# Two activation steps of the feed-forward layer moved ahead of the key copy on ScalarE

## The chip, the cores and the metric

The kernel runs on one core of a Trainium2 chip. Its metric is the device time of one execution in microseconds (us), lower is better. The engines of the core are TensorE (PE, whose weight loads the profile lists as PEld), VectorE (DVE), ScalarE (ACT), GpSimd (POOL) and SyncE (SP, which issues the DMAs here). Each engine works off its own list of instructions in order; semaphores order work between them.

## The reference

Eight sequences of 512 tokens with 256 features go through an attention-like layer with a recurrent state per head and then through a feed-forward layer whose output is turned into spike counts. Cut to what matters:

```python
# layer 1, per sequence b
q, k, v = split(layernorm(x) @ W_qkv.T)              # 16 heads of 16 features
k = (k - mean(k)) / sqrt(var(k) + 1e-5)              # over the 16 features of a head
# scan over the 512 tokens, a 16 x 16 state F per head
F   = retention * F + coef * outer(v_t, k_t)
y_t = (W_LTM + F) @ q_t
x   = x + layernorm(y @ W_o.T)
# layer 2
h   = square(relu(layernorm(x) @ W_fc.T))            # 256 -> 1024 features
y   = h @ W_proj.T                                   # 1024 -> 256
x   = x + layernorm(spike_count(y) / 5)              # five thresholds on y
```

## The kernel before

**Tiling.** A sequence b is one tile of work. The recurrence is unrolled over the value features: for each of 32 features (two halves of 16, one half covers 8 heads) VectorE makes one product `hebbian` (line 667, 128x512: the value row `vrep` times the normalised keys in PSUM bank `p_k`, into one of three banks `p_u`) and one prefix scan over the 512 tokens (`scan`, line 677). GpSimd multiplies each pair of scanned states by the queries (`read`, line 806), and TensorE sums them over features into bank `p_y` (`sums`, lines 318 and 323). The feed-forward layer has eight groups f = 0 to 7 of 128 hidden features: `up(b, f)` is six matmuls of 128x512 on TensorE into bank `p_c0` or `p_c1` in turn (line 375), `hidden(b, f)` on ScalarE is a ReLU from that bank into `hr` (line 521) and a square of it into `ht` (line 523), and `down` (line 348) multiplies `ht` by the second weight.

**Staging.** The program is written out by hand for each engine as `iteration(g, ...)` for g = 0 to 10, each with 16 slots s. In iteration g the recurrence of sequence g runs, together with the output projection, the residual and the beginning of the feed-forward layer of sequence g-1 (called b1), the rest of the feed-forward layer of sequence g-2 (b2), and the last norm of sequence g-3 (b3). The projections and norms of sequence g+1 (b) are made in it too. Flags say which of these exist: `now` (g < 8), `before` (1 <= g <= 8), `two_before` (2 <= g <= 9), `after` (g < 7). Nothing reorders the lists: the order of each engine's work is the order of the code.

**Key copy.** `norm_k(b, half)` on VectorE (line 659) writes the normalised keys `kf` of one half into SBUF. `copy_key(b, half)` on ScalarE (line 465, out `p_k`, in `kf`) brings them to the PSUM bank `p_k`, from which all 16 hebbian products of that half read. It waits for `k_done` (kf written) and for `hebb_done` of the last product of the half before, since there is one bank; the first hebbian of the half waits for it on `k_bank` (line 666). It happens at slot 0 and at slot 8 of each iteration.

**Around slot 0.** On TensorE slots 14 and 15 end with `up(b1, 0)`, `up(b1, 1)`, `up(b1, 2)`; slot 0 of the next iteration has `sums`, `project_v(g, 1)` (line 280, bank `p_a`), then `up(b2, 3)`, which overwrites the bank of `up(b2, 1)` and waits for its ReLU (`relu_done`, line 371). On VectorE slot 0 has the last scan of the sequence before, `statistics(4, b3, ...)` (lines 631 and 638, from iteration 3 on) and the first hebbian. On ScalarE slot 0 has `copy_key(g, 0)`, `deviation(4, b3)` (line 454), `copy_v(g, 1)` (line 465, `vf` from `p_a`, behind `project_v`) and steps of `hidden`. Slot 1 begins with `norm(4, b3)` (line 460, `spk`), which waits for `scales(4, b3)` of VectorE (lines 644 and 647), and goes on with `hidden(b2, 4)`, `square_k(g, 1)` (lines 478 and 479) and `hidden(b2, 5)`. TensorE's `key_variance` (line 300) of slot 2 waits for `square_k`. At slot 3 `deviation(1, b)` stands on ScalarE directly behind `hidden(b2, 7)`, and VectorE's `scales(1, b)` of slot 4 reads it.

Of the kernel before, what the change touches and what calls it, by code (L numbers as in the profile page):

```python
# [68 lines left out]
def build(nc, x, w_qkv, w_o, w_fc, w_proj, w_ltm, head_params, shared_params, ident, head_mask, pick, out):  # L69
    ctx = ExitStack()  # L70
    with ctx:
# [93 lines left out]
        def at(value):  # L165

            return max(value, 0) if isinstance(value, int) else value
# [273 lines left out]
        def _(act):  # L441
# [9 lines left out]
            def deviation(n, b):  # L451
                act.wait_ge(S[f"n{n}_var"], at(b + 1))
                eps = eps_sb[:, 1:2] if n == 4 else eps_sb[:, 0:1]
                nc.scalar.activation(dev[n - 1][:, :], moments[n - 1][:, :, 1], ACT.Sqrt, bias=eps).then_inc(S[f"n{n}_dev"], 1)  # L454

            def norm(n, b, src, dst, used, count):
                act.wait_ge(S[f"n{n}_step"], at(2 * (b + 1)))
                act.wait_ge(S[used], at(count))
                for u in range(TILES):
                    nc.scalar.activation(dst[:, u, :], src[:, u, :], ACT.Identity, scale=rdev[n - 1][:, u:u + 1],  # L460
                                         bias=nmr[n - 1][:, u:u + 1]).then_inc(S[f"n{n}_done"], 1)
# [5 lines left out]
            def norm1(b):  # L467
                norm(1, b, xa, xa, "x_in", 16 * (b + 1))

            def copy_xt(b, t):  # L470
                act.wait_ge(S["xt_low"], at(KT * (b - 1) + t + 1))
                copy(p_a[:, :], xf[:, t, :], "xt_turned", KT * b + t + 1, "xt_done")
                copy(xf[:, t, :], xt[:, 0, t, :], "xt_done", KT * b + t + 1, "xt_high")

            def square_k(b, half):
                act.wait_ge(S["k_proj"], at(2 * b + half + 1))
                act.wait_ge(S["k_done"], at(2 * b + half))
                nc.scalar.copy(kc[:, :], p_a[:, :])
                nc.scalar.activation(ksq[:, :], p_a[:, :], ACT.Square).then_inc(S["k_sq"], 1)

            def key_deviation(b, half):
                act.wait_ge(S["k_var"], at(2 * b + half + 1))
                nc.scalar.activation(kdev[:, :], p_a[:, 0:TILES * HH], ACT.Sqrt, bias=eps_sb[:, 0:1]).then_inc(
                    S["k_dev"], 1)

            def spread_k(b, half):
                act.wait_ge(S["k_rdev"], at(2 * b + half + 1))
                act.wait_ge(S["k_scale"], at(2 * b + half))
                scale = krd[:, :].rearrange("p (u h) -> p u h", h=HH).unsqueeze(2)
                nc.scalar.copy(krx[:, :, :, :], scale.broadcast_to([P, TILES, DK, HH])).then_inc(S["k_spread"], 1)  # L490

            def copy_v(b, half):
                act.wait_ge(S["v_out"], at(16 * (2 * (b - 1) + half + 1)))
                copy(p_a[:, :], vf[:, half, :], "v_proj", 2 * b + half + 1, "v_done")

            def copy_key(b, half):
                act.wait_ge(S["hebb_done"], DK * (2 * b + half))
                copy(kf[:, :], p_k[:, :], "k_done", 2 * b + half + 1, "k_bank")

            def copy_q(b, half):  # L500
                act.wait_ge(S["prod_done"], at(SLOTS * (b - 1) + HS * (half + 1)))
                copy(p_a[:, :], qf[:, half, :], "q_proj", 2 * b + half + 1, "q_done")

            def copy_y(b, half):
                act.wait_ge(S["o_proj"], at(2 * b))
                copy(p_y[:, :], yt[:, half, :], "sum_done", HS * b + 4 * (half + 1), "y_done")

            def copy_o(b, t):
                act.wait_ge(S["x1_turned"], at(KT * b))
                copy(p_c[(t + 1) % 2][:, :], oo[:, 2 * t:2 * t + 2, :].rearrange("p u d -> p (u d)"), "o_proj",  # L510
                     2 * b + t + 1, "o_done")
# [6 lines left out]
            def hidden(b, f):  # L518
                act.wait_ge(S["up_done"], at(FT * b + f + 1))
                act.wait_ge(S["h_done"], at(FT * b + f - 1))  # L520
                nc.scalar.activation(hr[:, f % 2, :], p_c[(f + 1) % 2][:, :], ACT.Relu).then_inc(S["relu_done"], 1)  # L521
                act.wait_ge(S["relu_done"], at(FT * b + f + 1))
                nc.scalar.activation(ht[:, f, :], hr[:, f % 2, :], ACT.Square).then_inc(S["h_done"], 1)  # L523

            def copy_yf(b, u):
                act.wait_ge(S["sign_done"], at(2 * (b - 1) + u // 2 + 1))
                copy(p_c[(u + 1) % 2][:, 0:D], yf[:, u, :], "down_done", TILES * b + u + 1, "yf_done")

            def signs(b, pair):
                act.wait_ge(S["yf_done"], at(TILES * b + 2 * (pair + 1)))  # L530
                act.wait_ge(S["count_done"], at(2 * (b - 1) + pair + 1))
                for j in range(STEPS):
                    last = nc.scalar.activation(sign[:, pair, j, :, :], yf[:, 2 * pair:2 * pair + 2, :], ACT.Sign,  # L533
                                                bias=drive_sb[:, j:j + 1], scale=BELOW_ONE)
                last.then_inc(S["sign_done"], 1)

            def copy_count(b, pair):
                act.wait_ge(S["res_done"], at(b))
                copy(p_c[(pair + 1) % 2][:, :], spk[:, 2 * pair:2 * pair + 2, :].rearrange("p u d -> p (u d)"),
                     "count_done", 2 * b + pair + 1, "spk_done")  # L540
# [26 lines left out]
            def iteration(g, now, before, two_before, after):  # L567
                b, b1, b2, b3 = g + 1, g - 1, g - 2, g - 3
                for s in range(SLOTS):
                    if before and now and s == 0: copy_key(g, 0)  # L570
                    if b3 >= 0 and s == 0: deviation(4, b3)
                    if b3 >= 0 and s == 1: norm(4, b3, spk, spk, "res_done", b3)
                    if now and s == HS: copy_key(g, 1)
                    if now and s == 0: copy_v(g, 1)
                    if two_before and s == 0:
                        hidden(b2, 1)
                        hidden(b2, 2)
                        hidden(b2, 3)
                    if two_before and s == 1: hidden(b2, 4)
                    if now and s == 1: square_k(g, 1)  # L580
                    if two_before and s == 1: hidden(b2, 5)
                    if now and s == 2: key_deviation(g, 1)
                    if before and s == 3: copy_y(b1, 1)
                    if now and s == 3: copy_q(g, 1)
                    if now and s == 4: spread_k(g, 1)
                    if two_before and s in (2, 3): hidden(b2, 4 + s)
                    if after and s == 3: deviation(1, b)
                    if before and s in (4, 5): copy_o(b1, s - 4)
                    if after and s == 5: norm1(b)
                    if before and s == 6: deviation(2, b1)  # L590
                    if two_before and s == 6: copy_yf(b2, 0)
                    if before and s == 8: norm(2, b1, oo, oo, "x1_done", b1)
                    if two_before and s in (7, 9, 11): copy_yf(b2, (s - 5) // 2)
                    if after and s == 9: copy_v(b, 0)
                    if two_before and s == 9: signs(b2, 0)
                    if two_before and s == 13: signs(b2, 1)
                    if after and s in (6, 7): copy_xt(b, s - 6)
                    if before and s == 10: deviation(3, b1)
                    if now and s == 11: copy_y(g, 0)
                    if after and s == 10: square_k(b, 0)  # L600
                    if before and s == 11: norm(3, b1, x1[b1 % 2], oo, "x1_done", b1 + 1)
                    if after and s == 12:
                        copy_q(b, 0)
                        spread_k(b, 0)
                    if before and s == 12:
                        copy_x1t(b1, 0)
                        copy_x1t(b1, 1)
                    if after and s == 11: key_deviation(b, 0)
                    if two_before and s == 13:
                        copy_count(b2, 0)  # L610
                        copy_count(b2, 1)
                    if before and s == 14: hidden(b1, 0)

            run(iteration)


# [282 lines left out]
```

## Time and profile before

| | us |
|---|---|
| median of 3 runs | 645.54 |
| lowest and highest of them | 640.6 and 649.18 |
| time of the profiled execution | 645.54 |
| its span, first to last instruction | 643.7 |
| its mean granted TensorE clock | 0.887 of full speed |

The profiled execution is the median of the runs; 1.84 us of its time lie outside the span. Times inside the trace count from the start of the span. VectorE is busy from one end to the other between about 33 us (first hebbian) and 556 us (last scan); before that the weights are split and the tables made, behind it the feed-forward layers of the last two sequences run with little else beside them.

### The profile page before, as it was taken

To read this page: it belongs to the slowest core of one execution; us is meant where nothing else is said; L and a number is where in the kernel's file an instruction comes from. 1 tells how busy PE (TensorE), PEld (TensorE's weight loads), DVE (VectorE), ACT (ScalarE), POOL (GpSimd) and SP (SyncE) were. 2 spreads that over 40 slices of the span, in tenths; PEclk is the share of its full clock that TensorE was granted. 3 is DMA by queue.
4 is the path that set the end of the run, shared out by engine and by line. 5 is a ranking of instruction groups with operands and counts; after the bars stand their busy time and mean duration, and the time that the engine had idled before them with its cause. 6 is when DMAs were issued, how large, how long until landed. Compare 5 with 4: busy or idle time off the path is not lost.

```text
span 643.7 us, 7831 instructions
## 1 busy us (share of the span) xinstructions
PE 496.4 (77%) x2248; PEld 319.9 (50%) x2256; DVE 548.2 (85%) x1024; ACT 336.8 (52%) x637; POOL 384.0 (60%) x181
## 2 busy tenths in 40 slices
PE   1584656277988799879986999699987995895981
PEld 0451323135765367446653676356653662474670
DVE  5899999999999999999999899989998999711101
ACT  4623112425655585557456646647555735658733
POOL 0446765777577776785586668757776857713101
PEclk9855878579999899889997999789978998898896
DMA  7554656465546364645555465446354753010000
GB/s 234 155 157 145 197 146 163 139 178 162 163 128 182 119 181 143 184 127 170 160 180 143 118 197 179 131 119 193 122 142 114 203 143 96 1 67 0 7 26 33
DMA packets 54730, 87.64 MB, mean 136 GB/s; under 512 B 5408, under 2 KB 19360, under 8 KB 54688
## 3 DMA queue, kind: packets, MB, share of 16 engines
q1 hardware_dynamic: 54112, 87.12, 47.3%
q8 instruction: 18, 0.29, 0.2%
q14 instruction: 24, 0.20, 0.1%
q10 hardware_dynamic: 576, 0.03, 0.1%
HBM read 78.74 MB, written 8.39 MB: 135 GB/s over the span
## 4 chain that ended last, share of the span: by engine, by line
PE 34%; DVE 23%; issue 21%; ACT 13%; POOL 7%; DMA 1%; POOLq 0%; ACTq 0%; DVEq 0%
DVE state L677 12%; PE p_c L375 9%; PE p_c L348 7%; POOL prod L806 6%; PE p_a L280 4%; DVE p_u L667 4%; PE p_y L323 4%; PE p_c L336 3%; ACT sign L533 3%; DVE stats L631 3%; PE p_c L357 2%; ACT spk L460 2%; ACT hr L521 2%; ACT oo L460 2%; PE p_a L309 1%
## 5 line engine op out<-in xcount | busy, mean ns | idle before, releaser
L806 POOL TENSOR_TENSOR prod<-state,qf 128x1024 f32<-128x1024 f32 x128 | 303.5, 2373 | 165.4 <-DVE state L677 153.1
L677 DVE TENSOR_TENSOR_SCAN state<-ret,p_u 128x512 f32<-128x512 f32 x256 | 308.6, 1211 | 0.0
L667 DVE TENSOR_TENSOR p_u<-vrep,p_k 128x512 f32<-128x512 f32 x256 | 172.2, 678 | 9.9 <-ACT p_k L465 9.9
L348 PE MATMUL p_c<-wproj_sb,ht 128*128 128x256 f32 x512 | 118.4, 383 | 1.4 <-ACT ht L523 1.4
L375 PE MATMUL p_c<-x1t,wfc_s 128*128 128x512 f32 x384 | 101.9, 414 | 11.4 <-ACT hr L521 9.1
L348 PEld LDWEIGHTS p_c<-wproj_sb,ht 128*128 128x128 f32 x512 | 94.8, 190 | 28.7 <-issue 9.2
L280 PE MATMUL p_a<-xt,wqkv_s 128*128 128x512 f32 x276 | 88.7, 464 | 25.7 <-POOL xt L822 14.6
L375 PEld LDWEIGHTS p_c<-x1t,wfc_s 128*128 128x128 f32 x384 | 74.2, 198 | 42.5 <-issue 23.3
L280 PEld LDWEIGHTS p_a<-xt,wqkv_s 128*128 128x128 f32 x276 | 58.2, 220 | 63.6 <-POOL xt L822 20.1
L323 PE MATMUL p_y<-prod,summer 128*32 128x512 f32 x512 | 82.5, 722 | 7.5 <-POOL prod L806 7.5
L521 ACT ACTIVATE hr<-p_c 128x512 f32<-128x512 f32 x64 | 38.1, 595 | 35.9 <-PE p_c L375 35.4
L533 ACT ACTIVATE sign<-yf,drive_sb 128x512 bf16<-128x512 f32 x80 | 50.9, 713 | 0.0
L817 POOL TENSOR_TENSOR x<-x,spk 128x1024 f32<-128x1024 f32 x8 | 19.0, 2375 | 47.5 <-ACT spk L460 47.5
L631 DVE BATCH_NORM_STATS2 stats<-spk 128x6 f32<-128x256 f32 x32 | 11.1, 412 | 42.1 <-ACT spk L465 42.1
L357 PE MATMUL p_c<-sign,ident_b 128*128 128x512 bf16 x72 | 22.5, 448 | 28.5 <-ACT sign L533 26.5
L523 ACT ACTIVATE ht<-hr 128x512 f32<-128x512 f32 x64 | 40.5, 633 | 2.0
L454 ACT ACTIVATE dev<-moments,eps_sb 128x4 f32<-128x4 f32 x32 | 9.4, 295 | 53.0 <-DVE moments L638 53.0
L465 ACT COPY vf<-p_a 128x512 f32<-128x512 f32 x15 | 8.8, 587 | 48.5 <-PE p_a L280 48.5
L274 PE MATMUL p_a<-ident_sb,xa 128*128 128x128 f32 x64 | 12.6, 331 | 26.0 <-ACT xa L460 13.0
L336 PE MATMUL p_c<-wo_sb,yt 128*128 128x256 f32 x128 | 30.4, 391 | 0.5 <-ACT yt L465 0.5
L323 PEld LDWEIGHTS p_y<-prod,summer 128*32 128x32 f32 x512 | 10.7, 115 | 39.6 <-issue 23.6
L822 POOL TENSOR_TENSOR xt<-xf,xt 128x512 fp32r<-128x512 f32 x16 | 20.4, 1272 | 15.6 <-ACT xt L465 15.6
(95 smaller groups left out, 505.0 us busy)
## 6 DMA issues: line engine op xcount, KB each, us to landing
vrep<-v_rows SPq DMA_DIRECT2D x256, 256.0 KB, 3.4
xa<-in_x SPq DMA_DIRECT2D x8, 512.0 KB, 5.4
v_rows<-vf SPq DMA_DIRECT2D x16, 256.0 KB, 2.3
x<-in_x SPq DMA_DIRECT2D x8, 512.0 KB, 4.3
out<-x SPq DMA_DIRECT2D x8, 512.0 KB, 3.1
prod<-in_w_fc SPq DMA_DIRECT2D x1, 1024.0 KB, 7.5
wproj_sb<-in_w_proj SPq DMA_DIRECT2D x1, 1024.0 KB, 10.2
state<-in_w_qkv SPq DMA_DIRECT2D x1, 512.0 KB, 6.0
```

What stands on the lines that cost most here:

```text
L280: last = pe.matmul(bank[:, :], wqkv_s[:, i, t, first_col:first_col + P], xt[:, j, t, :], start=(t == i == j == 0), stop=(t == KT - 1 and i ...
L323: last = pe.matmul(p_y[32 * grp:32 * grp + 32, :], summer[:, half, dl, grp, :], prod[:, s % NZ, grp % 2, :], start=False, stop=(dl == 3), ...
L336: last = pe.matmul(p_c[(t + 1) % 2][:, i * D:(i + 1) * D], yt[:, half, tokens(2 * t + i)], wo_sb[:, half, :], start=(half == 0), stop=(hal ...
L348: last = pe.matmul(p_c[(u + 1) % 2][:, 0:D], ht[:, f, tokens(u)], wproj_sb[:, f, :], start=(f == 0), stop=(f == FT - 1))
L357: last = pe.matmul(p_c[(pair + 1) % 2][:, :], ident_b[:, :], sign[:, pair, j, :, :], start=(j == 0), stop=(j == STEPS - 1))
L375: last = pe.matmul(p_c[(f + 1) % 2][:, :], wfc_s[:, i, t, f * P:(f + 1) * P], x1t[:, j, t, :], start=(t == i == j == 0), stop=(t == KT - 1 ...
L521: nc.scalar.activation(hr[:, f % 2, :], p_c[(f + 1) % 2][:, :], ACT.Relu).then_inc(S["relu_done"], 1)
L523: nc.scalar.activation(ht[:, f, :], hr[:, f % 2, :], ACT.Square).then_inc(S["h_done"], 1)
L533: last = nc.scalar.activation(sign[:, pair, j, :, :], yf[:, 2 * pair:2 * pair + 2, :], ACT.Sign, bias=drive_sb[:, j:j + 1], scale=BELOW_ONE)
L667: v.tensor_tensor(p_u[n % NU][:, :], vrep[:, n % NV, :], p_k[:, :], ALU.mult).then_inc(S["hebb_done"], 1)
L677: v.tensor_tensor_scan(state[:, s % NS, i, :], ret[:, r:r + 1].broadcast_to([P, L]), p_u[n % NU][:, :], 0.0, ALU.mult, ALU.add).then_inc(S ...
L806: p.tensor_tensor(prod[:, s % NZ, :, :], state[:, s % NS, :, :], qf[:, s // HS, :].unsqueeze(1).broadcast_to([P, 2, L]), ALU.mult).then_in ...
```

## The change

Only ScalarE's list changes. For each sequence, `hidden(., 1)` and `hidden(., 2)` stood in slot 0 of the iteration after the one in which their matmuls are issued, behind `copy_key`, `deviation(4)` and `copy_v`. Now they stand in slot 15 of the iteration of their matmuls, directly behind `hidden(., 0)` of slot 14, and so ahead of `copy_key(g, 0)`, `deviation(4)` and `copy_v(g, 1)` of the next iteration. No instruction, wait or buffer is added or taken away.

```diff
@@ scalar engine, iteration()
-                    if two_before and s == 0:
-                        hidden(b2, 1)
-                        hidden(b2, 2)
-                        hidden(b2, 3)
+                    if two_before and s == 0: hidden(b2, 3)
...
                     if before and s == 14: hidden(b1, 0)
+                    if before and s == 15:
+                        hidden(b1, 1)
+                        hidden(b1, 2)
```

ScalarE at the turn from iteration 4 to iteration 5, before. The first two rows are `hidden(3, 0)`, `p_k<-kf` is `copy_key(5, 0)`, `dev3` is the deviation of norm 4, `vf<-p_a` is `copy_v(5, 1)`, and behind it come `hidden(3, 1)` and `hidden(3, 2)`.

```order
L521 ACTIVATE hr<-p_c1 128x512
L523 ACTIVATE ht<-hr 128x512
L465 COPY p_k<-kf 128x512
L454 ACTIVATE dev3<-moments3,eps_sb 128x4
L465 COPY vf<-p_a 128x512
L521 ACTIVATE hr<-p_c0 128x512
L523 ACTIVATE ht<-hr 128x512
L521 ACTIVATE hr<-p_c1 128x512
L523 ACTIVATE ht<-hr 128x512
```

The same place of ScalarE now:

```order
L521 ACTIVATE hr<-p_c1 128x512
L523 ACTIVATE ht<-hr 128x512
L521 ACTIVATE hr<-p_c0 128x512
L523 ACTIVATE ht<-hr 128x512
L521 ACTIVATE hr<-p_c1 128x512
L523 ACTIVATE ht<-hr 128x512
L465 COPY p_k<-kf 128x512
L454 ACTIVATE dev3<-moments3,eps_sb 128x4
L465 COPY vf<-p_a 128x512
```

The key copy has gone from behind one ReLU and square to behind three. The turns into iterations 2 to 7 are alike (the turn into 2 has no `dev3`). In iteration 8, which has no key copy, the two steps pass `dev3` alone. ScalarE there, as a difference of the new list against the old one:

```order
 L521 ACTIVATE hr<-p_c1 128x512
 L523 ACTIVATE ht<-hr 128x512
-L454 ACTIVATE dev3<-moments3,eps_sb 128x4
-L521 ACTIVATE hr<-p_c0 128x512
-L523 ACTIVATE ht<-hr 128x512
-L521 ACTIVATE hr<-p_c1 128x512
-L523 ACTIVATE ht<-hr 128x512
```

The deviation, removed from here, comes behind the two steps again. The lists of TensorE, VectorE, GpSimd and SyncE are the same as before.

## Rows read from the trace of the kernel before

**Rows 1.** The page: busy time by engine, and the chain that ended last by engine.

```profile
PE 496.4 (77%) x2248; PEld 319.9 (50%) x2256; DVE 548.2 (85%) x1024; ACT 336.8 (52%) x637; POOL 384.0 (60%) x181
...
PE 34%; DVE 23%; issue 21%; ACT 13%; POOL 7%; DMA 1%; POOLq 0%; ACTq 0%; DVEq 0%
```

**Rows 2.** VectorE's waits: line waited for, us in total, times, longest us.

```profile
DVE p_u L667 <- ACT p_k L465: 9.9, 12, 1.9
```

**Rows 3.** One iteration: length, then each engine's busy time, clock, DMA.

```profile
289.00:357.50 68.50, 59.81 (x284) 39.62 (x284) 66.03 (x121) 40.68 (x79) 47.44 (x23) 0.93 0.52 154
```

**Rows 4.** Timeline into iteration 4: start, us, engine, line, [idle before <-releaser].

```profile
287.22 0.60 ACT L521 ACTIVATE hr<-p_c 128x512 f32<-128x512 f32 x1 [3.52 <-PE p_c L375]
...
288.39 0.58 ACT L465 COPY p_k<-kf 128x512 f32<-128x512 f32 x1
...
292.66 0.59 ACT L465 COPY vf<-p_a 128x512 f32<-128x512 f32 x1 [3.46 <-PE p_a L280]
...
289.10 1.29 DVE L667 TENSOR_TENSOR p_u<-vrep,p_k 128x512 f32<-128x512 f32 x2 [0.60 <-ACT p_k L465]
```

**Rows 5.** Timeline of TensorE into iteration 4 and beyond.

```profile
281.76 1.25 PE L357 MATMUL p_c<-sign,ident_b 128*128 128x512 bf16 x5 [3.54 <-ACT sign L533]
...
284.63 5.34 PE L375 MATMUL p_c<-x1t,wfc_s 128*128 128x512 f32 x18
...
290.90 1.66 PE L280 MATMUL p_a<-xt,wqkv_s 128*128 128x512 f32 x6
293.89 3.02 PE L375 MATMUL p_c<-x1t,wfc_s 128*128 128x512 f32 x12 [1.32 <-ACT hr L521]
```

**Rows 6.** Timeline into iteration 5, TensorE and VectorE.

```profile
353.11 5.24 PE L375 MATMUL p_c<-x1t,wfc_s 128*128 128x512 f32 x18
...
357.48 1.29 DVE L667 TENSOR_TENSOR p_u<-vrep,p_k 128x512 f32<-128x512 f32 x2 [1.89 <-ACT p_k L465]
```

**Rows 7.** Two stretches of `project_q` and one of `up`: columns as in rows 3.

```profile
340.59:343.52 2.93, 2.93 (x7) 2.27 (x8) 2.93 (x4) 0.00 (x0) 1.83 (x1) 0.50 0.52 171
273.50:275.15 1.65, 1.65 (x8) 1.34 (x9) 1.65 (x3) 0.00 (x0) 1.65 (x1) 1.00 0.75 179
...
284.63:286.10 1.47, 1.47 (x8) 1.18 (x5) 1.47 (x2) 0.00 (x0) 1.24 (x1) 0.50 0.54 183
```

**Rows 8.** Timeline into iteration 2: ScalarE, TensorE, VectorE.

```profile
153.92 0.59 ACT L465 COPY p_k<-kf 128x512 f32<-128x512 f32 x1
...
150.82 4.45 PE L375 MATMUL p_c<-x1t,wfc_s 128*128 128x512 f32 x18 [2.16 <-POOL x1t L822]
...
156.03 1.27 DVE L667 TENSOR_TENSOR p_u<-vrep,p_k 128x512 f32<-128x512 f32 x2
```

**Rows 9.** Timeline of slots 1 to 8 of iteration 4: TensorE, ScalarE, VectorE.

```profile
299.64 1.06 PE L323 MATMUL p_y<-prod,summer 128*32 128x512 f32 x8
300.98 1.06 PE L300 MATMUL p_a<-mean_sb,ksq 128*128 128x8 f32 x8 [0.27 <-ACT ksq L479]
...
296.72 2.08 ACT L460 ACTIVATE spk<-spk,nmr,rdev 128x256 f32<-128x256 f32 x4
...
300.32 0.60 ACT L479 ACTIVATE ksq<-p_a 128x512 f32<-128x512 f32 x1
...
307.52 0.28 ACT L454 ACTIVATE dev<-moments,eps_sb 128x4 f32<-128x4 f32 x1
...
295.04 0.58 DVE L647 TENSOR_SCALAR nmr<-moments,rdev 128x1 f32<-128x1 f32 x4
...
307.84 0.18 DVE L644 RECIPROCAL rdev<-dev 128x4 f32<-128x4 f32 x1
...
323.19 1.29 DVE L667 TENSOR_TENSOR p_u<-vrep,p_k 128x512 f32<-128x512 f32 x2 [0.19 <-ACT p_k L465]
```

**Rows 10.** Timeline of slot 0 of iteration 8: TensorE.

```profile
557.91 1.06 PE L323 MATMUL p_y<-prod,summer 128*32 128x512 f32 x8
559.04 4.41 PE L375 MATMUL p_c<-x1t,wfc_s 128*128 128x512 f32 x18
```

## The prediction, written before the changed kernel was run

> **What bounds the kernel now.** I read the page's busy times first, then VectorE's waits, then the busy time of a single iteration, and at last the timelines of ScalarE, TensorE and VectorE side by side where one iteration turns into the next. Over the whole span VectorE is busy 85% of the time and TensorE 77% [rows 1]. That average hides two stages. In the main stage, one iteration of 68.50 us has 66.03 us of VectorE work in it [rows 3], so VectorE has about 2.5 us free in it. The rest of its idleness lies in the last stage, where it has little to do. So in the main stage every delay that reaches VectorE's list goes straight into the time, and a delay elsewhere costs nothing until it reaches VectorE.
>
> The one place in the main stage at which VectorE is late is the first product of a half, which waits for the key copy of ScalarE: 9.9 us in 12 waits [rows 2]. At the turn into iteration 4 the reader should follow three engines. TensorE runs the 18 matmuls of `up` 0, 1 and 2 from 284.63 us for 5.34 us, to 289.97 [rows 5]. ScalarE has waited 3.52 us for the first six of them, starts the ReLU of `hidden` 0 at 287.22, and only then can run the key copy, at 288.39. VectorE starts at 289.10, after 0.60 us of idleness laid to that copy [rows 4]. The copy itself was not short of its input; it stood in the queue behind `hidden` 0, which waits for TensorE. The turn into iteration 5 shows the same with 1.89 us of idleness [rows 6]. So at slot 0 TensorE's `up`, ScalarE's `hidden` and the key copy form one chain that already ends later than VectorE's own work. There is no cover there for anything put into this chain.
>
> **Part 1: two steps ahead of the key copy, iterations 3 to 7.** The key copy now waits for `hidden` 1 and 2 too, and `hidden` 2 waits for the last of the 18 matmuls. The new chain is: end of the `up` matmuls, then 0.10 us until ScalarE starts (project_v ends at 290.90 + 1.66 = 292.56 [rows 5] and its copy starts at 292.66 [rows 4]), then 1.17 us from the start of a ReLU to the start of the copy that follows its square (288.39 - 287.22), then 0.71 us from the start of the key copy to VectorE's start (289.10 - 288.39) [rows 4]. That is 1.98 us behind TensorE. At iteration 4 VectorE would start at 289.97 + 1.98 = 291.95 and not at 289.10: 2.85 us later. At iteration 5 TensorE ends at 353.11 + 5.24 = 358.35, so VectorE would start at 360.33 and not at 357.48: again 2.85 us [rows 6]. `hidden` 1 doesn't lengthen this, as its matmuls end six matmuls earlier and its two instructions fit into the time of these. Nothing shortens the chain ahead of it: it begins with VectorE's own scales of norm 3 and shifts as VectorE shifts. The five turns into iterations 3 to 7 have the same shape: 5 x 2.85 = 14.25 us.
>
> **Part 2: the turn into iteration 2.** No feed-forward statistics exist yet, and VectorE did not wait for the copy: that ran from 153.92 to 154.51, and VectorE's product started at 156.03, when its scans were over. Now the copy comes behind the matmuls that end at 150.82 + 4.45 = 155.27, and VectorE starts at 155.27 + 1.98 = 157.25 [rows 8]: 1.22 us later, the slack of 1.5 us being used up.
>
> **Part 3: what TensorE gets back.** `up` 3 waited 1.32 us for the ReLU of `hidden` 1, which stood behind the copy of `project_v` [rows 5]. That wait goes, since the ReLU is now done long before. `copy_v` itself isn't late: the key copy would end near 291.9 and the deviation, 0.3 us, near 292.2, and `project_v`'s result comes at 292.56. So TensorE gains 1.32 us in slot 0 and, seen from VectorE's shifted clock, 2.85 us more. I cost this gain at nothing, because VectorE is the bound and does not wait for TensorE until slot 4. At slot 8 there is a wait of 0.19 us [rows 9] that such a lead could remove, at most 1 us in all.
>
> **Part 4: the norm in slot 1.** What is queued behind the later copy on ScalarE meets a second wait. `norm(4)` needs VectorE's scales, which end at 295.04 + 0.58 = 295.62 before, and 298.47 with VectorE 2.85 us late. Before, ScalarE came to it at 296.72 without waiting; now it waits until about 298.55, 1.83 us later than before. The key squares behind it move from 300.32 to 302.15 and TensorE's `key_variance` from 300.98 to 302.81 [rows 9]. The chain goes on to the deviation of norm 1, which ended at 307.80, just ahead of VectorE's reading it at 307.84 [rows 9]. It would be 1.83 us later while VectorE is 2.85 us later: 1.02 us of cover, no cost. This price is not zero for certain, and its other end is in the rivals.
>
> **Part 5: the end.** In iteration 8 there is no key copy. `hidden` 1 and 2 there move out from behind the deviation. `up` 3 began at 559.04, where the sums ahead of it ended at 557.91 + 1.06 = 558.97 [rows 10]: 0.07 us to gain. In iteration 9 the deviation comes later by two steps, but what reads it stands behind `hidden` 3 in any case. I take 0 us, between -0.1 and +0.5.
>
> **Sum.** 14.25 + 1.22 + 0 = 15.5 us. On the profiled execution, span 643.7 + 15.5 = 659.2 us, and with the 1.84 us outside the span 661.0 us. The profiled execution is the median of the runs shown, so the forecast is 661.0 us, 2.4% slower.
>
> **Rivals.** *A, the clock falls otherwise at the turns.* The wait before the copy is 0.60 us at one turn and 1.89 us at the next, and the difference is `project_q`: the same six matmuls took 1.65 us at a granted clock of 1.00 and 2.93 us at 0.50 [rows 7], 1.28 us more. Of the five turns, those into 3 and 4 are of the short kind and those into 5, 6 and 7 of the long. The change moves the turns in time, so each may get the other level. If all three long ones become short, 3 x 1.28 = 3.8 us come off; together with the 1 us at slot 8 that is 15.5 - 4.8 = 10.7 us, 656 us, under 2%. If the two short ones become long, 2.6 us are added: 664 us. This spread belongs to the forecast.
>
> *B, a new gap on TensorE in slot 1 and 2.* By parts 3 and 4 TensorE finishes its sums 1.3 us sooner (they ended at 299.64 + 1.06 = 300.70) and gets `key_variance` 1.83 us later: idle from about 299.4 to 302.8, 3.4 us, where there were 0.27 us [rows 9]. The row ahead of `up` shows what such a gap did: 3.54 us of idleness before the spike matmuls, and the granted clock is 0.50 soon after, from 284.63 to 286.10 [rows 5, 7]. If the clock falls here too, each group of six matmuls at half clock costs 1.28 us. Between `key_variance` and the deviation stand three such groups (`up` 6, `project_q`, `up` 7). One slow group uses up the cover of 1.02 us and leaves 0.26 us, two leave 1.54 us, on VectorE, in each of five iterations: 1.3 to 7.7 us more, 662 to 669 us. The Trainium skill bears on this in "TensorE: Matmul & The Clock Gate", section "What's actually happening": the slow state is the default and activity releases it. By that rule the gap brings the slow clock and the time of B; by the row of this stretch alone, which was dense before, the forecast stands.
>
> *C, TensorE and ScalarE are the bound after all.* The chain that ended last gives TensorE the larger share, 34% against 23% [rows 1], and it enters slot 0 through the very 1.32 us wait. If the pace of an iteration were set by that loop and VectorE's waits were only its echo, each of the six turns would gain the 1.32 us: 7.9 us off, 637.6 us. It decides if VectorE has idle time to give away, more than the 1.32 us, beside the copy. Against it: VectorE has only about 2.5 us free of 68.5, and all of it is the wait that the change lengthens [rows 3, 4, 6].
>
> *D, the key copy isn't moved in effect*, because the matmuls of `up` 1 and 2 are over sooner than I read: 645 us. Against it: the 18 matmuls end 1.6 us behind the copy's old start [rows 4, 5].
>
> **How the numbers follow.** The forecast with the spread of A has 0.70, B 0.20, C 0.04, D 0.04; 0.02 are left for what I have not seen. The three runs before lie between 640.6 and 649.18 us, so the median of a few may miss by 2 us on top. Two per cent, about what a measurement of this kernel can tell from no change, is 12.9 us: the line is at 658.4 us. Of the forecast's 0.70 some 0.24 lie below it (long turns that become short, and the scatter of the runs), of B all lie above. So slower by over 2% 0.66, within 2% 0.24 + 0.04 and a part of the unseen, 0.30, faster 0.04. The range takes in A's low end with 3 us of scatter below it and all of B but its uppermost part: 653 to 668 us.
>
> **What the profile would show.** Right: ScalarE has the key copy of slot 0 behind three ReLU and square pairs, starting about 1.3 us behind the last `up` matmul; VectorE's wait for `p_k` grows from 0.6 to 1.9 us to 3.4 to 4.7 us at five turns and from nothing to 1.2 us at the turn into iteration 2, in total from 9.9 to about 25 us; `up` 3 has no wait for the ReLU any more; `norm(4)` waits for VectorE's scales. Wrong: if the wait at the turns grows by clearly less than 2.8 us, the chain ahead has shortened, and the granted clock from `project_q` to `up` is the first thing to look at; if the time is over 664 us, new waits of VectorE at slot 4 (for the deviation) or slot 8 (for the key copy) must carry it; if it is under 645 us, VectorE was not the bound.

## The result and the profile after

| | before | changed |
|---|---|---|
| median, us | 646.75 (4 runs) | 666.05 (4 runs) |
| lowest and highest | 640.6 to 649.18 | 664.48 to 668.09 |
| profiled execution, us | 645.54 | 665.73 |
| its span, us | 643.7 | 663.9 |
| mean granted clock | 0.887 | 0.865 |

The ratio is 1.0327 with a 95% interval of 1.0284 to 1.0371: the change makes the kernel 3.3% slower. The forecast was 661.0 us with a range of 653 to 668. Ratios in this document leave out executions that lie over 1.5% above the fastest of their kernel, which concerns two of the ten runs of e4 alone.

The page of the changed kernel, busy time by engine and the chain that ended last by engine, as in [rows 1]:

```profile
PE 510.3 (77%) x2256; PEld 330.5 (50%) x2256; DVE 548.3 (83%) x1024; ACT 337.1 (51%) x637; POOL 383.5 (58%) x181
...
PE 34%; issue 22%; DVE 20%; ACT 13%; POOL 10%; DMA 1%; POOLq 0%; ACTq 0%; DVEq 0%
```

VectorE did the same work, 548.3 us against 548.2, in 20.2 us more. So its idle time grew by the whole loss. Its waits in the changed kernel, as in [rows 2]:

```profile
DVE p_u L667 <- ACT p_k L465: 29.1, 13, 4.7
...
DVE rdev L644 <- ACT dev L454: 10.0, 10, 4.7
```

The wait for the key copy went from 9.9 to 29.1 us, and its longest case from 1.9 to 4.7 us. The second row, the wait for a deviation, was 3.5 us in all in the kernel before. Only 1.9 us of the growth lie in the main stage; the rest lies behind the last scan, in a stage whose length hardly changed (87.5 us and 87.3 before). One iteration of the changed kernel, columns as in [rows 3]:

```profile
298.00:370.00 72.00, 61.61 (x284) 41.09 (x285) 66.00 (x120) 41.01 (x80) 47.35 (x22) 0.91 0.47 147
```

From one turn's first product to the next, into iterations 4 and 5, it is 71.6 us (370.49 - 298.86), where it was 68.4 (357.48 - 289.10 in [rows 4, 6]), around the same 66 us of VectorE's work. The turn into iteration 4 answers to [rows 4] (ScalarE, VectorE) and [rows 5] (TensorE):

```profile
294.17 0.60 ACT L521 ACTIVATE hr<-p_c 128x512 f32<-128x512 f32 x1 [3.50 <-PE p_c L375]
...
295.57 0.60 ACT L521 ACTIVATE hr<-p_c 128x512 f32<-128x512 f32 x1
...
296.98 0.60 ACT L521 ACTIVATE hr<-p_c 128x512 f32<-128x512 f32 x1
...
298.14 0.58 ACT L465 COPY p_k<-kf 128x512 f32<-128x512 f32 x1
...
299.61 0.59 ACT L465 COPY vf<-p_a 128x512 f32<-128x512 f32 x1 [0.67 <-PE p_a L280]
...
291.79 5.15 PE L375 MATMUL p_c<-x1t,wfc_s 128*128 128x512 f32 x18
...
297.87 1.65 PE L280 MATMUL p_a<-xt,wqkv_s 128*128 128x512 f32 x6
299.36 2.95 PE L375 MATMUL p_c<-x1t,wfc_s 128*128 128x512 f32 x12
...
298.86 1.29 DVE L667 TENSOR_TENSOR p_u<-vrep,p_k 128x512 f32<-128x512 f32 x2 [4.63 <-ACT p_k L465]
```

The three ReLUs stand 1.40 and 1.41 us apart, which is TensorE's pace for one `up` group; ScalarE's own two instructions took 1.17 us in the kernel before (288.39 - 287.22). TensorE's matmuls end at 291.79 + 5.15 = 296.94; VectorE starts at 298.86, 1.92 us behind (forecast 1.98). The wait of 1.32 us ahead of `up` 3 is gone, as forecast. Into iteration 5 the wait is 4.66 us, against 1.89 in [rows 6], and the turn into iteration 2 answers to [rows 8]:

```profile
149.64 6.00 PE L375 MATMUL p_c<-x1t,wfc_s 128*128 128x512 f32 x18 [2.40 <-POOL x1t L822]
...
156.84 0.58 ACT L465 COPY p_k<-kf 128x512 f32<-128x512 f32 x1
...
157.55 1.29 DVE L667 TENSOR_TENSOR p_u<-vrep,p_k 128x512 f32<-128x512 f32 x2 [2.60 <-ACT p_k L465]
```

The 18 matmuls took 6.00 us here and 4.45 before, so the wait is 2.60 us and not the 1.22 of the forecast. Slots 1 to 8 of iteration 4 answer to [rows 9]:

```profile
304.79 0.58 DVE L647 TENSOR_SCALAR nmr<-moments,rdev 128x1 f32<-128x1 f32 x4
...
305.41 2.07 ACT L460 ACTIVATE spk<-spk,nmr,rdev 128x256 f32<-128x256 f32 x4 [3.19 <-DVE nmr L647]
...
309.65 1.23 PE L300 MATMUL p_a<-mean_sb,ksq 128*128 128x8 f32 x8 [3.54 <-ACT ksq L479]
310.73 2.91 PE L375 MATMUL p_c<-x1t,wfc_s 128*128 128x512 f32 x6
...
317.76 0.28 ACT L454 ACTIVATE dev<-moments,eps_sb 128x4 f32<-128x4 f32 x1
...
318.08 0.18 DVE L644 RECIPROCAL rdev<-dev 128x4 f32<-128x4 f32 x1 [0.49 <-ACT dev L454]
...
333.43 1.29 DVE L667 TENSOR_TENSOR p_u<-vrep,p_k 128x512 f32<-128x512 f32 x2 [0.21 <-ACT p_k L465]
```

Here is the second loss. The norm waits 3.19 us for VectorE's scales, TensorE stands idle for 3.54 us ahead of `key_variance` (0.27 before), and then `up` 6 takes 2.91 us. The granted clock at that place and during two runs of `project_q`, columns as in [rows 7]:

```profile
311.00:312.00 1.00, 1.00 (x3) 0.81 (x3) 1.00 (x2) 0.21 (x1) 0.85 (x1) 0.50 0.00 0
...
279.21:282.10 2.89, 2.89 (x7) 2.20 (x8) 2.89 (x4) 0.00 (x0) 1.83 (x1) 0.50 0.58 146
350.82:353.70 2.88, 2.88 (x7) 2.22 (x8) 2.88 (x4) 0.00 (x0) 1.84 (x1) 0.50 0.63 180
```

`up` 6 ran at 0.50, and the deviation reached VectorE 0.49 us late, in each of iterations 3 to 6. `project_q` ahead of the turn ran at 0.50 now also before the turn into iteration 4, where it had 1.00 in [rows 7]. In iteration 8, TensorE's `up` 3 starts right behind the sums (578.30 + 1.07), which answers to [rows 10]:

```profile
578.30 1.07 PE L323 MATMUL p_y<-prod,summer 128*32 128x512 f32 x8
579.30 4.46 PE L375 MATMUL p_c<-x1t,wfc_s 128*128 128x512 f32 x18
```

**Where the 20.2 us of the span went.** VectorE's waits in us, read from the timelines:

| | before | changed | forecast for changed |
|---|---|---|---|
| turn into iteration 2 | 0 | 2.60 | 1.22 |
| into 3, 4 | 0.66, 0.60 | 4.35, 4.63 | 3.5, 3.45 |
| into 5, 6, 7 | 1.89, 1.87, 1.84 | 4.66, 4.65, 4.65 | 4.7 each |
| slot 4, iterations 3 to 6 | 0 | 0.49, 0.49, 0.48, 0.48 | 0 |
| slot 8, iterations 3 to 7 | 1.76 together | 2.26 together | 1.76 |

The turns give 25.54 - 6.86 = 18.7 us, slot 4 gives 1.9, slot 8 gives 0.5. The first product of the recurrence came 1.2 us earlier (32.04 against 33.20), in a stage that the change doesn't touch. The last stage is 0.2 us longer. That makes 20.1 of 20.2 us.

### The profile page after: what moved, and what is told of

The parts are those of the page before. It is cut to its first block, busy times and chain, and to the rows that moved or that the text cites. A ratio compares the mean times of both kernels' runs of the same rounds, so it can differ in the third digit from the quotient of the medians.

```text
span 663.9 us, 7839 instructions
## 1 busy us (share of the span) xinstructions
PE 510.3 (77%) x2256; PEld 330.5 (50%) x2256; DVE 548.3 (83%) x1024; ACT 337.1 (51%) x637; POOL 383.5 (58%) x181
## 4 chain that ended last, share of the span: by engine, by line
PE 34%; issue 22%; DVE 20%; ACT 13%; POOL 10%; DMA 1%; POOLq 0%; ACTq 0%; DVEq 0%
DVE state L677 10%; PE p_c L375 10%; POOL prod L806 8%; PE p_c L348 7%; DVE p_u L667 4%; PE p_a L280 4%; PE p_y L323 4%; ACT sign L533 4%; PE p_c L336 3%; PE p_c L357 3%; ACT oo L460 2%; DVE stats L631 2%; ACT spk L460 2%; ACT hr L521 1%; PE p_c L366 1%
## 5 line engine op out<-in xcount | busy, mean ns | idle before, releaser
L667 DVE TENSOR_TENSOR p_u<-vrep,p_k 128x512 f32<-128x512 f32 x256 | 171.8, 677 | 29.1 <-ACT p_k L465 29.1
L375 PE MATMUL p_c<-x1t,wfc_s 128*128 128x512 f32 x384 | 109.9, 439 | 3.6 <-POOL x1t L822 2.4
L280 PE MATMUL p_a<-xt,wqkv_s 128*128 128x512 f32 x276 | 91.7, 476 | 27.3 <-POOL xt L822 15.2
L348 PEld LDWEIGHTS p_c<-wproj_sb,ht 128*128 128x128 f32 x512 | 94.8, 190 | 29.1 <-issue 9.4
L375 PEld LDWEIGHTS p_c<-x1t,wfc_s 128*128 128x128 f32 x384 | 80.4, 214 | 34.6 <-issue 12.9
L280 PEld LDWEIGHTS p_a<-xt,wqkv_s 128*128 128x128 f32 x276 | 60.8, 230 | 66.1 <-POOL xt L822 20.7
L357 PE MATMUL p_c<-sign,ident_b 128*128 128x512 bf16 x80 | 25.5, 460 | 25.5 <-ACT sign L533 25.0
L300 PE MATMUL p_a<-mean_sb,ksq 128*128 128x8 f32 x128 | 18.2, 269 | 27.7 <-ACT ksq L479 27.7
L300 PEld LDWEIGHTS p_a<-mean_sb,ksq 128*128 128x128 f32 x128 | 16.9, 205 | 37.9 <-ACT ksq L479 37.0
L323 PEld LDWEIGHTS p_y<-prod,summer 128*32 128x32 f32 x512 | 10.7, 115 | 38.4 <-issue 21.5
```

The source lines that it names most:

```text
L280: last = pe.matmul(bank[:, :], wqkv_s[:, i, t, first_col:first_col + P], xt[:, j, t, :], start=(t == i == j == 0), stop=(t == KT - 1 and i ...
L323: last = pe.matmul(p_y[32 * grp:32 * grp + 32, :], summer[:, half, dl, grp, :], prod[:, s % NZ, grp % 2, :], start=False, stop=(dl == 3), ...
L348: last = pe.matmul(p_c[(u + 1) % 2][:, 0:D], ht[:, f, tokens(u)], wproj_sb[:, f, :], start=(f == 0), stop=(f == FT - 1))
L357: last = pe.matmul(p_c[(pair + 1) % 2][:, :], ident_b[:, :], sign[:, pair, j, :, :], start=(j == 0), stop=(j == STEPS - 1))
L375: last = pe.matmul(p_c[(f + 1) % 2][:, :], wfc_s[:, i, t, f * P:(f + 1) * P], x1t[:, j, t, :], start=(t == i == j == 0), stop=(t == KT - 1 ...
L667: v.tensor_tensor(p_u[n % NU][:, :], vrep[:, n % NV, :], p_k[:, :], ALU.mult).then_inc(S["hebb_done"], 1)
```

## The experiments

Ratios are to the kernel before on the same chip, with 95% intervals. e1 to e4, e5 to e9, and e10 and e11 ran on three chips, on which the kernel before had medians of 645.46, 646.70 and 644.65 us, so a difference of one or two us between two of these groups shows little.

**e1_copy_second.** The key copy back behind `hidden` 0, the two steps still ahead of the deviation and the value copy.

```diff
-                    if before and now and s == 0: copy_key(g, 0)
...
                     if before and s == 14: hidden(b1, 0)
+                    if after and s == 15: copy_key(b, 0)
                     if before and s == 15:
                         hidden(b1, 1)
                         hidden(b1, 2)
```

> The changed kernel with the key copy of slot 0 put back directly behind hidden 0, and so ahead of hidden 1 and 2; the deviation of norm 4 and the value copy stay behind the two steps. If the key copy's place in ScalarE's queue is the cause (my theory), VectorE's waits for p_k at the turns into iterations 2 to 7 fall back to 0.6 to 1.9 us and the time to that of the kernel before, 640 to 649 us. If the loss came from what else the two steps passed (deviation, value copy, and with them norm 4 and the gap on TensorE), the time stays above 655 us. If TensorE's wait of 1.32 us for the ReLU had been the bound, the time falls to about 638 us.

Measured: 642.62 us, ratio 0.9952 (0.9917 to 0.9987). The whole loss is gone with the key copy's place alone. What else the two steps passed costs nothing that shows in the time, and the rival of a TensorE bound, 638 us, isn't met either. The expectation for the waits missed: they are 1.82 to 2.22 us at the turns into iterations 3 to 7, 10.7 us together where the kernel before has 6.9, and there are none at slots 4 and 8, where it has 1.8. The profiled execution is one of the two longest of its ten, and in it the 18 `up` matmuls into iteration 3 took 5.34 us, which had taken 4.45. I did not test where these turn waits come from.

**e2_one_step.** `hidden` 1 alone ahead of the key copy, shown against the changed kernel.

```diff
-                    if two_before and s == 0: hidden(b2, 3)
+                    if two_before and s == 0:
+                        hidden(b2, 2)
+                        hidden(b2, 3)
...
-                    if before and s == 15:
-                        hidden(b1, 1)
-                        hidden(b1, 2)
+                    if before and s == 15: hidden(b1, 1)
```

> The change with hidden 1 alone ahead of the key copy; hidden 2 stays at its old place. If the copy waits for the end of one group of six up matmuls more, each of the five turns with long waits costs 1.40 us (the group's time at full clock) and not 2.8 us, so VectorE's waits at the turns are about 2.0 or 3.3 us and the time is 652 to 657 us, half of the loss. If it is ScalarE's own work that counts, each turn costs 1.17 us. If the place ahead of the deviation and the value copy counted, the time would be as in the changed kernel, 664 us or more.

Measured: 652.94 us, ratio 1.0098 (1.006 to 1.0136). VectorE at the turns into iterations 4 and 5 of this kernel:

```profile
292.26 1.29 DVE L667 TENSOR_TENSOR p_u<-vrep,p_k 128x512 f32<-128x512 f32 x2 [2.04 <-ACT p_k L465]
...
362.45 1.29 DVE L667 TENSOR_TENSOR p_u<-vrep,p_k 128x512 f32<-128x512 f32 x2 [3.21 <-ACT p_k L465]
```

Into 4 that is 0.60 + 1.44 and into 5 it is 1.89 + 1.32 us: a group of TensorE's matmuls, and more than ScalarE's 1.17 us. Into 6 and 7 the waits are 1.99 and 2.04 us, only 0.12 and 0.20 more than before, since these turns changed from the long kind to the short: `project_q` took 1.65 and 1.87 us there, and 2.93 before. So the time, about a third of the loss, is lower than one step costs at a turn that keeps its kind; that price is read from the turns into 3, 4 and 5. The slot 4 waits of 0.46 to 0.50 us are there too, behind a TensorE gap of about 1.97 us ahead of `key_variance`, here in iteration 4:

```profile
303.05 1.34 PE L300 MATMUL p_a<-mean_sb,ksq 128*128 128x8 f32 x8 [1.97 <-ACT ksq L479]
304.24 2.91 PE L375 MATMUL p_c<-x1t,wfc_s 128*128 128x512 f32 x6
```

The granted clock of TensorE from 304 to 306 us:

```profile
304.00:306.00 2.00, 2.00 (x6) 1.71 (x7) 2.00 (x3) 0.44 (x2) 1.56 (x2) 0.50 0.00 0
```

**e3_copy_first and e4_copy_first_old.** The key copy ahead of `hidden` 0, in the changed kernel and in the kernel before.

```diff
-                    if before and now and s == 0: copy_key(g, 0)
...
+                    if after and s == 14: copy_key(b, 0)
                     if before and s == 14: hidden(b1, 0)
```

> The changed kernel with the key copy ahead of hidden 0, 1 and 2. It then waits for VectorE's last product of the sequence alone. By my theory VectorE's waits at the turns are gone (18.7 us of waits less than in the changed kernel, 6.9 us less than before), and as TensorE no longer waits for the ReLU, its lead of 1.3 us covers most of what could come late at slots 4 and 8: 637 to 641 us. If TensorE and ScalarE are as long a chain over the whole iteration as VectorE, the waits come back at slots 4 and 8 and the time is 643 to 647 us.

> The kernel before with the key copy alone moved ahead of hidden 0; hidden 1 and 2 stay behind the value copy. VectorE's waits at the turns go, but TensorE keeps its wait of 1.32 us for the ReLU at up 3 and has no lead: VectorE, 0.6 to 1.9 us earlier at each turn, meets the deviation at slot 4 (which was 0.04 us ahead of it) and the key copy at slot 8 (0.2 us late). By my theory about all of the gain is given back there: 642 to 646 us, and 3 to 6 us more than with the two steps moved as well. If those places have cover, it is as fast as that kernel, 637 to 641 us.

Measured: e3 637.45 us, ratio 0.9861 (0.9823 to 0.9899); e4 648.04 us, ratio 1.0009 (0.9969 to 1.0049). e3 came out as my theory expected. e4 is 2 us above the range expected of it, and it is 10.6 us slower than e3, where I had expected 3 to 6. The profiled execution of e4, 650.34 us, is the longest of its runs (from 640.37), so its waits are those of a long one; how large they are in a median run is not shown. VectorE has no wait at the turns in either kernel. In e4 it waits at slot 4 instead, here in iterations 4 and 5:

```profile
311.05 0.18 DVE L644 RECIPROCAL rdev<-dev 128x4 f32<-128x4 f32 x1 [1.94 <-ACT dev L454]
...
379.35 0.18 DVE L644 RECIPROCAL rdev<-dev 128x4 f32<-128x4 f32 x1 [1.93 <-ACT dev L454]
```

The two are 68.30 us apart; in the kernel before the turns into iterations 5 and 6 are 68.36 us apart (425.84 - 357.48). So the kernel before seems to have two chains of one length, and moving the key copy alone only changes where VectorE waits for TensorE's. The ratio of 1.0009 shows that the time did not fall; the lengths of the chains rest on one trace of each kernel. The same move with `hidden` 1 and 2 early is worth 10.6 us more. `up` 3 waits 1.32 us at six turns of e4 and not in e3, which makes 7.9 us; the rest was not taken apart. The two steps that cost 20 us ahead of the key copy help behind it.

**e5_norm_later.** The changed kernel with norm 4 behind `hidden` 5.

```diff
-                    if b3 >= 0 and s == 1: norm(4, b3, spk, spk, "res_done", b3)
...
                     if two_before and s == 1: hidden(b2, 5)
+                    if b3 >= 0 and s == 1: norm(4, b3, spk, spk, "res_done", b3)
```

> The changed kernel with norm 4 of slot 1 moved behind hidden 5, so that ScalarE doesn't wait for VectorE's scales ahead of the key squares. If that wait opens TensorE's gap of 3.54 us before key_variance, and the granted clock of 0.50 behind the gap makes the deviation of slot 4 late, then the gap falls below 1 us, up 6 takes about 1.6 us again and not 2.9, and VectorE's waits of 0.49 us at slot 4 in iterations 3 to 6 are gone: 2 us less than the changed kernel, 664 us, with the turn waits as they were (4.4 to 4.7 us, or 1.3 us less at a turn whose clock comes out otherwise). If the slot 4 waits have another cause they stay.

Measured: 657.9 us, ratio 1.0191 (1.0126 to 1.0256). TensorE in slots 1 and 2 of iteration 5, from the sums to `up` 6:

```profile
372.85 1.07 PE L323 MATMUL p_y<-prod,summer 128*32 128x512 f32 x8
373.84 1.06 PE L300 MATMUL p_a<-mean_sb,ksq 128*128 128x8 f32 x8
374.76 1.65 PE L375 MATMUL p_c<-x1t,wfc_s 128*128 128x512 f32 x6
```

No gap, `up` 6 in 1.65 us, and no wait of VectorE at slot 4: the chain from the norm's wait over the gap and the slow `up` 6 to slot 4 is shown. The time fell by 8 us where I had expected 2. The turn waits are 1.08, 4.54, 3.42, 4.49, 3.43 and 4.46 us, 4.1 us less together than in the changed kernel, and the 2.3 us of slot 8 are gone as well. `project_q` took 1.65 or 1.66 us ahead of each of the turns into 3 to 7, and 2.93 at four of the five in the changed kernel. So the turns are about half of the gain, and I had not foreseen that.

**e6_filled_gap, e8_filled_gap_copy_first, e11_filled_gap_old.** 14 matmuls more where TensorE waits for the second set of signs, in the changed kernel, in e3, and in the kernel before. Their result is overwritten. The wait for `x1t` now stands ahead of the one for the signs.

```diff
             def count_spikes(b, pair, next_too):
-                pe.wait_ge(S["sign_done"], at(2 * b + pair + 1))
                 if next_too: pe.wait_ge(S["x1t_done"], at(KT * (b + 1) + pair + 1))
+                if next_too and pair == 1:
+                    for j in range(14):
+                        pe.matmul(p_c[0][:, :], ident_b[:, :], sign[:, 0, j % STEPS, :, :], start=True, stop=True)
+                pe.wait_ge(S["sign_done"], at(2 * b + pair + 1))
```

> The changed kernel with 14 matmuls more (identity times signs already there, into bank p_c0, whose result is overwritten and not used) where TensorE waits 3.54 us for the second set of signs ahead of the turn. If the granted clock of 0.50 behind that gap lengthens sums and up 0, the sums take 1.1 us and not 1.9, the 18 up matmuls 4.4 us and not 5.2, VectorE's waits at the turns into iterations 3 to 7 fall from 4.65 to about 3.0 us, and the time to about 657 us. If the clock there doesn't matter, or the added matmuls end too late, the time stays at 664 to 668 us or rises.

> The same 14 matmuls added to the kernel with the key copy ahead of hidden 0, 1 and 2. VectorE waits for no step of TensorE at the turns there, so by my theory the faster clock is worth nothing: 636 to 639 us, within 0.3% of that kernel. If TensorE's pace counted anywhere else in the iteration, the time falls below 635 us.

> The kernel before with the 14 added matmuls alone. VectorE's waits for p_k at slot 0 (0.6 to 1.9 us, 6.9 us in all) should go to zero, since sums and up 0 end 1.6 us sooner. If the kernel has a second chain of about the same length, as the kernel with the key copy alone moved showed, the deviation of slot 4 is late instead by up to 2 us an iteration and the time stays between 642 and 648 us. If not, it is 638 to 640 us.

Measured: e6 654.33 us (about 657 expected), ratio 1.0137 (1.0084 to 1.019); e8 633.59 us, ratio 0.9824 (0.977 to 0.9877); e11 634.14 us, ratio 0.985 (0.9788 to 0.9912). TensorE of e6 ahead of the turn into iteration 5 (line numbers are 3 higher behind the added lines):

```profile
351.88 3.19 PE L357 MATMUL p_c<-sign,ident_b 128*128 128x512 bf16 x14
354.99 1.25 PE L360 MATMUL p_c<-sign,ident_b 128*128 128x512 bf16 x5
356.17 1.06 PE L323 MATMUL p_y<-prod,summer 128*32 128x512 f32 x8
357.17 4.45 PE L378 MATMUL p_c<-x1t,wfc_s 128*128 128x512 f32 x18
```

The granted clock of the first part of these `up` matmuls, in the changed kernel:

```profile
363.39:366.00 2.61, 2.61 (x12) 2.16 (x9) 2.41 (x9) 0.18 (x1) 2.38 (x2) 0.69 0.27 100
```

And in e6:

```profile
357.17:360.00 2.83, 2.83 (x16) 2.35 (x13) 2.83 (x5) 1.11 (x2) 2.58 (x2) 1.00 0.60 177
```

With the gap filled the clock stays at 1.00, the sums take 1.06 us and not 1.93, and the 18 matmuls take 4.45 and not 5.19 us. The waits at the turns into 3 to 7 fall to 1.80, 1.79, 2.16, 1.80 and 3.07 us. The last is the 3.0 that I expected, and there `project_q` was 2.93 us as before; at the others it took 1.65 to 2.03 us, so there the wait fell further. Why it did is not shown; 3.9 us of the gain come back at slot 4, where the waits are now 1.99, 0.48, 2.05 and 1.32 us. e8 missed its expectation downwards: VectorE has no waits at the turns there, but the last scan and, above all, the end of the kernel come sooner. In e3 VectorE's main stage ended at 548.60 us and 86.7 us followed; in e8 it ended at 546.98 and 84.6 followed, at a granted clock of 0.90 and not 0.88. That the added matmuls gave this is not shown: e3 and e8 ran on different chips, the intervals of their ratios overlap, and in e10, which has the same added matmuls, the last stage took 87.9 us. e11 missed outright: I had expected the gain to be given back at slot 4 as in e4. The timeline of e11 has no wait of VectorE at slot 4 and none at slot 0. Besides two waits in iteration 0 (0.81 and 0.44 us), the two that are left in its main stage are these:

```profile
320.80 1.29 DVE L670 TENSOR_TENSOR p_u<-vrep,p_k 128x512 f32<-128x512 f32 x2 [0.18 <-ACT p_k L468]
517.21 1.29 DVE L670 TENSOR_TENSOR p_u<-vrep,p_k 128x512 f32<-128x512 f32 x2 [0.88 <-ACT p_k L468]
```

TensorE of e11 around the added matmuls into iteration 4, where the granted clock was 1.00 from 277.49 to 283.17 us:

```profile
277.49 3.18 PE L357 MATMUL p_c<-sign,ident_b 128*128 128x512 bf16 x14
280.99 1.25 PE L360 MATMUL p_c<-sign,ident_b 128*128 128x512 bf16 x5 [0.31 <-ACT sign L536]
283.17 4.46 PE L378 MATMUL p_c<-x1t,wfc_s 128*128 128x512 f32 x18
```

Against [rows 5], where the second spike matmuls began at 281.76 us and `up` ended at 289.97, this stretch takes 6.6 us (287.63 - 280.99) and not 8.2. That is how e11 differs from e4: e4 took the key copy out of TensorE's chain and left the chain as long as it was; e11 makes the chain itself 1.6 us shorter, so it ends sooner at slot 0 and at slot 4.

**e9_three_steps.** `hidden` 3 ahead of the key copy as well.

```diff
+                    if two_before and s == 0: hidden(b2, 3)
                     if before and now and s == 0: copy_key(g, 0)
...
-                    if two_before and s == 0: hidden(b2, 3)
```

> The changed kernel with hidden 3 ahead of the key copy as well. Its matmuls come behind sums (1.0 us), project_v (1.6 us) and take 1.4 us. If the price is TensorE's time until the last group waited for, each turn into iterations 2 to 7 costs about 4.0 us more, VectorE's waits there are about 8.5 us, and the time is about 690 us. If the price were ScalarE's own work it would be 1.17 us a turn, 673 us.

Measured: 695.15 us, ratio 1.0768 (1.0711 to 1.0826). The turns into iterations 2 and 4:

```profile
161.51 1.29 DVE L667 TENSOR_TENSOR p_u<-vrep,p_k 128x512 f32<-128x512 f32 x2 [6.60 <-ACT p_k L465]
...
309.65 1.30 DVE L667 TENSOR_TENSOR p_u<-vrep,p_k 128x512 f32<-128x512 f32 x2 [8.98 <-ACT p_k L465]
```

The time is 29 us above the changed kernel's, against 24 forecast by TensorE's time and 7 by ScalarE's work. The turn waits are 6.60, 5.78, 8.98, 7.36, 7.42 and 8.99 us, 19.6 us more together than in the changed kernel. Slot 4 has 7.1 us in four waits, 5.1 us more, and the last stage takes 91.1 us and not 87.5. So the turns themselves cost less than the 24 us, and the rest came at places that I had not priced. A third step costs more than the first two, since its matmuls stand behind the sums and the value projection.

**e10_combined.** e8 and e5's edit together.

> The key copy ahead of hidden 0, 1 and 2, the 14 added matmuls in the gap ahead of the turn, and norm 4 of slot 1 behind hidden 5. The kernel without the last edit has two waits of VectorE of about 0.5 us at slot 4 and two of 0.2 us at slot 8 in its main stage; these should go, so 632 to 634 us. If norm 4 later makes something else late, it is slower than 635 us.

Measured: 634.91 us, ratio 0.9852 (0.9777 to 0.9928), above the 632 to 634 that I expected. As the trace has it, VectorE waits nowhere between 63.70 us and its last scan, so the waits went as expected, and the time is still no better than that of e8 and e11. The main stage, from first product to last scan, is 513.0 us and was 514.7 in e8, but the last stage took 87.9 us and not 84.6. With VectorE's waits used up, what is left is its own work and the last stage. Why the last stage was longer is open.

## Why the prediction was right or wrong

**The bound and the main mechanism: right, and shown.** VectorE's list was the bound, and the key copy behind TensorE's `up` groups was the loss. Putting the copy back behind `hidden` 0 takes all of it away (e1), one step costs less (e2), three cost more (e9), and the wait of a turn grows with TensorE's 1.40 us a group (1.34, 1.44 and 1.32 us for one step at the turns into 3, 4 and 5). The chain of 1.98 us behind the last matmul measured 1.92. At the three turns that were long before, 2.77, 2.78 and 2.81 us were added where 2.85 was forecast.

**Part 2 and rival A: a term mis-sized.** The forecast of 15.5 us in all was 4.7 us short of the 20.2 measured. 1.4 us of this is the turn into iteration 2 (2.60 and not 1.22) and 2.0 us the turns into 3 and 4, which cost 3.69 and 4.03 us and not 2.85; the other three cost 0.2 us less than forecast. The rest is the 1.9 us of part 4 below, 0.5 us at slot 8 and 0.2 us in the last stage, less the 1.2 us of the earlier start. The lower clock fell on work that had had the higher: the `up` matmuls at the turn into 2, `project_q` at that into 4 (2.93 and not 1.65 us). The turn into 3 kept `project_q` at 1.67 us and lost the time behind it: from the start of the second spike matmuls to the end of `up` 2 it took 9.2 us and not 8.3. Rival A named the change of both short turns to the long kind, 2.6 us, as its upper end. By the waits that came true, with 2.0 us, but its cause, `project_q`, was there only at the turn into 4, and A said nothing of the turn into 2. I had taken the middle of A as no change. That the clock sets the length of such a turn is shown by e6: at the turn into 7, where `project_q` stayed at 2.93 us, filling the gap alone took 1.6 us off the wait. Why the change moved the slow stretches where it did is not shown.

**Part 4: the step that failed.** It priced the new wait of norm 4 at nothing, with 1.02 us of cover. The shift came out as reckoned, but the forecast's cover held for the higher clock alone. TensorE's gap of 3.54 us (3.4 forecast in rival B) was followed by the clock at 0.50 and by a deviation 0.49 us too late, 1.9 us in four iterations. That is rival B at its lower end; it had 0.20 and happened. A group of six at the lower clock would have used up the cover and left 0.26 us by B's own sum; 0.49 us came, because `key_variance` and `project_q` took 0.17 and 0.18 us more as well, from start to start. B counted five iterations, but iteration 7 has no deviation of norm 1, so it is four. e5 shows the chain: without the gap there is no wait at slot 4. This place agrees with the Trainium skill, "TensorE: Matmul & The Clock Gate", section "What's actually happening", where the slow state is the default and activity releases it: 2.91 us for `up` 6 behind the gap, 1.65 without. I weighed that rule and gave it too small a chance.

**Part 3: right as far as it goes.** TensorE's 1.32 us came back and was worth nothing under the later key copy. The waits at slot 8, which this lead might have removed, grew by 0.5 us. Moving the two steps was worth 10.6 us when the key copy was out of the way (e3 against e4), so the gain that the change was able to make is real and lies behind the copy.

**Part 5: right.** The last stage, from the last scan on, took 87.5 us and not 87.3.

**Rivals C and D.** C, a pure TensorE bound, would have been 637.6 us and is refuted as it stood, since VectorE's waits took the whole loss. There is some truth in it: by e4 and e11 a chain over TensorE and ScalarE is about as long as VectorE's work and its waits in the kernel before. D is refuted by the ReLUs' starts.

**Open.** Why all five turns of the changed kernel were long, while those of e5 alternate between 3.4 and 4.5 us, was not taken apart. In e5 `project_q` was short at every turn, and the 18 `up` matmuls took 5.2 to 5.3 us into 3 and 5 and 4.45 us into 4 and 6. The traces show where the clock was low, but I made no run that moves only the turn's place in time. That the 1.2 us earlier start of the recurrence is scatter is argued from the other runs, whose first product comes at 31.8 to 33.0 us, and not shown.

## What to carry to other kernels

Before work is moved ahead of another item in an in-order queue, ask what the moved work waits for, and who waits for the item that it passes: the price is the time until the moved work's input is there, here TensorE's 1.40 us a group, where that is longer than the time that it takes itself, here 1.17 us. A handoff that the bound engine waits for belongs ahead of everything in its queue that waits for a third engine, and the moved steps may follow right behind it. When a wait goes away, look for the next one in the same loop before counting the gain: taking the copy out alone gave 0, taking it out with the steps behind it gave 1.4%, shortening TensorE's chain gave 1.5%.

## What the runs showed of the hardware

Fourteen matmuls ahead of each turn, whose result nobody reads, made the kernel before 1.5% faster (634.14 against 644.65 us). The granted clock stayed at 1.00 where TensorE had waited 3.5 us, and where it had been 0.50 behind that wait [rows 5, 7]. I had expected their gain to be given back. In e2 the clock was at 0.50 after 1.97 us of idleness and the eight matmuls of 8 columns of `key_variance` (1.34 us), and `up` 6 took 2.91 us, as it did behind the 3.54 us of the changed kernel.
